# A gated attention and feed-forward block: new instruction orders on four engines, first and last tile in row halves, and the offset's product first in each down product

## The chip, the cores and the metric

The kernel runs on one core of a Trainium2 chip. The metric is device time in microseconds (us) of one execution. Three runs of the kernel before took 75.23, 75.17 and 74.64 us, a median of 75.17. One further execution was profiled; all rows below are from it. Its engines are named as the profile names them: PE (TensorE matmul; PEld its weight loads), DVE (VectorE), ACT (ScalarE), POOL (GpSimd), and SP, which here only issues transfers.

## The reference, cut to what matters

```
x = x + tanh(g_xattn) * xattn(layernorm(x), ctx)      # x, ctx: (4, 256, 256)
x = x + tanh(g_ffn)   * ffn(layernorm(x))

xattn(x, w):   # per row of 128 (x) and per 128x128 block (w): scale by amax to fp8, back to f32, then
    einsum('emk,enk->emn', xq, wq)
ffn(x):        # w_gate, w_up (1024, 256), w_down (256, 1024): ternary by their mean absolute value
    h = silu(bit_linear(x, w_gate)) * bit_linear(x, w_up)    # bit_linear: rows of x rounded to 8 bits
    h = ln_weight * h * rsqrt(mean(h*h) + eps)
    return bit_linear(h, w_down)                             # rows of h rounded to 8 bits
```

## The kernel before, in words

The 1024 rows of `x` are cut into eight tiles of 128 rows, T = 8: tile t is half j = t % 2 of batch b = t // 2. Every step is a small function of the kernel, defined once for the engine that can run it; the order of the calls, written out by hand at the end of each engine's block, is the order in which that engine works. Nothing else sets the order: each instruction waits on semaphores (`wait_ge`) for what it needs, and whatever stands behind it on the same engine waits too.

The work has four stages. **Loading and attention** (tiles in halves of four, index i or HT): DVE takes mean and variance of a tile (`x_stats`, `x_aggr`); `centre_x` subtracts the mean; `x_amaxes`, `root_1`, `x_max` and `x_invert` make the scales, `scale_x` (POOL, 128x1024) applies them, and `halve_x`, `small_x`, `low_x` split the result into three fp8 parts that PE turns and adds (`turn_x`). The context goes the same way: `ctx_amax`, `turn_ctx_max`, `ctx_column_max`, `ctx_diagonal`, `spread_ctx_max`, `ctx_clip`, `ctx_invert`, then `scale_ctx` on POOL (128x1024), `halve_ctx`, `small_ctx`, `low_ctx`, `turn_ctx`. `attn(t)` is the product; `add_attn(t)` on DVE scales it by `gain` (`attn_gain` on POOL) and adds it to `x`, giving `x1`. **Weights**: `abs_sum` (ACT), `weight_sum` (PE), `weight_scale` and `weight_invert` (DVE), `round_weights`, `ternary`, `turn_weights` (PE), `move_weights`. **Gate and up**: per tile `x1_stats`, `x1_aggr`, `centre_x1`, then per batch `row_amax2`, `root_2` (POOL), `row_max2`, `row_invert2`, `quant_2`, `turn_q2`, `move_q2`, `row_scales`; per tile `gate` and `up` on PE, `gate` on ACT (silu), `gated` on DVE, which writes h. **Down**: `square_sum` (ACT), `weigh_h` (h times `lnw`, on POOL or DVE), `h_amax`, `root_3` (POOL), `row_max3`, `row_invert3`, `quant_3`, `turn_q3`, `move_q3`, `down` on PE, `down_gains`, and `residual` (DVE) or `scale_down` with `add_x1`, which give y.

`down(t)` adds, to the eight products of the turned h with the turned weights, a ninth that takes off an offset which the quantised h carries (`unbias` times the column sums `wd_sum`); before, that one is the last of the nine. Its bank in PSUM is free when the tile before it in that bank has been read (`down_wait`). Transfers: SP loads tile 0 of x, batch 1, half of the context, the two gates, batches 2 and 3, the other half of the context, the three weights and `lnw`, in this order; ACT loads tile 1. All results leave through SP, the last batch as two tiles.

Of the kernel before, what the change touches and what calls it, by code (L numbers as in the profile page):

```python
# [8 lines left out]
F32 = mybir.dt.float32  # L9
# [4 lines left out]
P = 128  # L14
# [25 lines left out]
def flamingo_gated_block(  # L40
# [11 lines left out]
    B, S, D = x.shape  # L52
    F = w_gate.shape[0]
    J = S // P
# [15 lines left out]
    with ExitStack() as stack:  # L70
# [232 lines left out]
        def wait_y(eng, t):  # L303
            shared = t in Y_SHARED
            eng.wait_ge(s_yp if shared else s_y, sum((m in Y_SHARED) == shared for m in range(t + 1)))

        @block.sync
        def _(sp):
            def load_x(b):
                sp.dma_start(x_sb[:, b * J:(b + 1) * J, :], x_v[:, b]).then_inc(d_x[b], 16)  # L310

            def load_x_tile(j):
                sp.dma_start(x_sb[:, j, :], x_v[:, 0, j]).then_inc(d_x[0], 16)
# [18 lines left out]
            load_x_tile(0)  # L332
            load_x(1)
# [16 lines left out]
            sp.wait_ge(s_out, 16 * (B - 1 + J))  # L350

        @block.gpsimd
        def _(pool):
# [156 lines left out]

            root_1(0)
            scale_x(0)
            x_gains(0)
            scale_ctx(0)
            ctx_gain(0)
            centre_x(7)
            root_1(1)
            weight_unit(GATE)
# [4 lines left out]
            centre_x1(0)  # L523
            ctx_gain(1)
            x_gains(1)
            weight_unit(UP)
            attn_gain(2)
            weight_unit(DOWN)
            root_2(0)
            attn_gain(3)  # L530
# [3 lines left out]
            ternary(DOWN)  # L534
            row_scales(1)
            quant_2(1)
# [6 lines left out]
            weigh_h(1)  # L543
            root_2(3)
            centre_x1(7)
            root_3(1)
            weigh_h(2)
            weigh_h(3)
            row_scales(3)
            down_gains(0)  # L550
            root_3(2)
            down_gains(1)
            root_3(3)
            quant_3(1)
            root_3(4)
            weigh_h(5)
# [16 lines left out]
        def _(act):  # L573
            act.dma_start(x_sb[:, 1, :], x_v[:, 0, 1]).then_inc(d_x_second, 16)
# [124 lines left out]
            centre_x(0)  # L699
# [3 lines left out]
            halve_x(0)  # L703
            centre_x(4)
            gates_tanh()
            centre_x(5)
            abs_sum(GATE)
            move_x(0)
            centre_x(6)
            abs_sum(UP)  # L710
            ctx_diagonal(1)
            move_ctx(0)
            abs_sum(DOWN)
            round_weights(UP)
            move_weights(0)
            halve_ctx(1)
            halve_x(1)
            centre_x1(1)
            move_weights(2)
            move_weights(3)  # L720
# [7 lines left out]
            centre_x1(4)  # L728
            part_attn(7)
            centre_x1(5)  # L730
# [3 lines left out]
            quant_2(2)  # L734
            centre_x1(6)
            gate(2)
            move_weights(4)
# [7 lines left out]
            move_down_sums()  # L745
            move_q3(0)
            gate(5)
# [4 lines left out]
            move_q3(1)  # L752
            gate(7)
            quant_3(3)
            move_q3(2)
            scale_down(1)
            square_sum(6)
            move_q3(3)
            scale_down(2)
# [5 lines left out]
            move_q3(7)  # L765

        @block.vector
        def _(dve):
            def x_stats(t):
                if t % J == 0:  # L770
                    dve.wait_ge(d_x[t // J], 16)
                elif t == 1:
                    dve.wait_ge(d_x_second, 16)
                dve.bn_stats(bn[:, t, :], x_sb[:, t, :]).then_inc(s_bn, 1)  # L774
# [206 lines left out]

            def residual(t):
# [19 lines left out]
            x_stats(5)  # L1002
            x_aggr(4)
            ctx_column_max(0)
            small_x(0)
            x_aggr(5)
            x_stats(6)
            ctx_clip(0)
            x_aggr(6)
            ctx_invert(0)  # L1010
            low_x(0)
            ctx_amax(1)
            x_stats(7)
# [51 lines left out]
            row_amax2(2)  # L1065
            x1_stats(6)
            row_max2(2)
            add_attn(7)
            row_invert2(2)
            x1_aggr(6)  # L1070
            x1_stats(7)
            gated(1)
            h_amax(0)
            x1_aggr(7)
            gated(2)
            row_max3(0)
            move_q2(2)
            row_invert3(0)
            h_amax(1)
            row_amax2(3)  # L1080
            row_max3(1)
            row_max2(3)
            gated(3)
            row_invert3(1)
            row_invert2(3)
            move_weights(5)
            h_amax(2)
            gated(4)
            h_amax(3)
            row_max3(2)  # L1090
            move_q2(3)
            row_invert3(2)
            gated(5)
            row_max3(3)
            weigh_h(4)
            row_invert3(3)
# [19 lines left out]
            residual(5)  # L1116
            residual(6)
# [3 lines left out]
        def _(pe):  # L1121
# [149 lines left out]
            def down(t):  # L1271
                if t in SPLIT:
                    pe.wait_ge(s_q3Th[1], 1)
                else:
# [9 lines left out]
            turn_x(0)  # L1284
            weight_sum(GATE)
            turn_ctx_max(1)
# [3 lines left out]
            attn(0)  # L1290
            attn(1)
            turn_weights(0)
            turn_weights(1)
            weight_sum(DOWN)
            attn(2)
            attn(3)
            turn_weights(2)
# [8 lines left out]
            up(0)  # L1306
            attn(7)
            turn_q2(1)
            gate(1)
            up(1)  # L1310
            gate(2)
            turn_weights(4)
            up(2)
            turn_q2(2)
# [3 lines left out]
            turn_weights(5)  # L1318
# [5 lines left out]
            up(5)  # L1324
            down(0)
            gate(6)
            turn_q3(1)
            up(6)
            gate(7)
            turn_q3(2)  # L1330
            down(1)
            up(7)
            turn_q3(3)
            down(2)
# [30 lines left out]
```

## Time and profile before

| what | us |
|---|---|
| median of three runs | 75.17 (74.64 to 75.23) |
| the profiled execution's own time | 74.58 |
| its span, first to last instruction | 72.8 |
| DVE busy, in the span | 62.0 (85%) |
| POOL busy | 58.7 (81%) |
| ACT busy | 55.3 (76%) |
| PE busy | 49.1 (67%) |

So 1.78 us lie around the span. In the timeline a row gives the start (us from the span's start), the time that it took, the engine, the line of the kernel, the operation, output and input tiles with their shapes, and in brackets how long the engine had been idle and on what the wait ended. Instructions of one engine overlap a little: the next may start before the last has ended, so what one of a row costs its queue is the distance to the next start. A row of waits gives the engine, its line and output, what it waited for, and the total, the times and the longest. A row of the stretches gives start and end, its length, then for PE, PEld, DVE, ACT and POOL the busy time and the instructions.

### The profile page before, as it was taken

The page shows a single profiled execution, that of the slowest core. Times are in us where ns is not written, and L with a number is a line of the kernel's source. Part 1 is how long each engine was busy: PE and PEld are TensorE (multiplying, and loading weights), DVE is VectorE, ACT ScalarE, POOL GpSimd, SP SyncE. Part 2 cuts the span into 40 slices and gives each one's busy share as a digit, 9 for nine tenths or more (in the row PEclk, how much of TensorE's full clock was granted, in tenths as well). Part 3 has the DMA queues.
Part 4 walks back from the last instruction along what each step waited for, and adds up shares of the span by engine and source line. Part 5 has one row for each costly group of instructions (what it writes and reads, how often), then busy time and mean ns, then how long its engine had stood idle before and what let it go on. Part 6 is the DMA issues. An engine that isn't in the chain of part 4 may idle for free.

```text
span 72.8 us, 1386 instructions
## 1 busy us (share of the span) xinstructions
PE 49.1 (67%) x400; PEld 33.7 (46%) x400; DVE 62.0 (85%) x155; ACT 55.3 (76%) x84; POOL 58.7 (81%) x89
## 2 busy tenths in 40 slices
PE   0000248999899555546883896939999996959940
PEld 0000028879786464422230542616564744848920
DVE  0197999889789998989999999899999998997440
ACT  3370075998899999694799999999999999973300
POOL 6816838739899998989999998999999989559900
DMA  0889999999200000000000000000000000000185
GB/s 9 285 253 292 336 365 364 347 401 414 104 0 5 9 0 0 5 0 0 0 0 0 5 0 0 0 0 9 0 0 0 0 0 5 0 0 9 62 334 180
DMA packets 5003, 6.90 MB, mean 95 GB/s; under 512 B 260, under 2 KB 3844, under 8 KB 4996
## 3 DMA queue, kind: packets, MB, share of 16 engines
q1 hardware_dynamic: 4852, 6.69, 27.0%
q10 hardware_dynamic: 144, 0.13, 0.5%
q8 instruction: 3, 0.05, 0.3%
q14 instruction: 4, 0.03, 0.1%
HBM read 5.77 MB, written 1.05 MB: 94 GB/s over the span
## 4 chain that ended last, share of the span: by engine, by line
POOL 29%; PE 17%; issue 15%; DVE 15%; DMA 12%; SPq 4%; ACT 4%; POOLq 0%; DVEq 0%
DMA wg_sb<-in_L_ffn_w_gate_dram 12%; POOL hw L479 5%; DVE amax L960 5%; DVE h L948 4%; PE ps_u L1227 4%; PE ps_d L1278 4%; POOL m L448 3%; ACT w_junk L608 3%; POOL c_v L398 3%; POOL x_v L389 3%; PE ps_x L1278 2%; PE ps_g L1227 2%; POOL x1c L452 2%; PE ps_spare L1256 2%; POOL w_tern L508 2%
## 5 line engine op out<-in xcount | busy, mean ns | idle before, releaser
L479 POOL TENSOR_TENSOR hw<-h,lnw 128x1024 f32<-128x1024 f32 x6 | 14.2, 2364 | 0.3 <-DVE m L966 0.2
L948 DVE SCALAR_TENSOR_TENSOR h<-ps_u,row_scale,silu 128x1024 f32<-128x1024 f32 x8 | 10.2, 1278 | 0.4 <-issue 0.4
L667 ACT ACTIVATE silu<-ps_g,row_scale 128x1024 f32<-128x1024 f32 x8 | 8.9, 1111 | 1.1 <-PE ps_g L1227 1.1
L1227 PE MATMUL ps_u<-wuT,q2T 128*128 128x512 f16 x32 | 8.2, 377 | 2.3 <-DVE h L948 2.1
L960 DVE TENSOR_REDUCE amax<-hw 128x1 f32<-128x1024 f32 x8 | 9.7, 1207 | 0.0
L1227 PE MATMUL ps_g<-wgT,q2T 128*128 128x512 f16 x32 | 8.2, 379 | 1.4 <-ACT silu L667 1.4
L675 ACT ACTIVATE h_sq<-h 128x1025 f16<-128x1025 f32 x8 | 8.5, 1066 | 0.1
L1134 PE MATMUL ps_x<-ident_f,c_pmax 128*32 128x128 f32 x4 | 1.2, 414 | 8.7 <-DVE c_pmax L836 8.7
L1278 PE MATMUL ps_d<-wdT,q3T 128*128 128x256 f16 x48 | 6.2, 272 | 1.0 <-DVE y L985 0.7
L691 ACT ACTIVATE q3T<-ps_spare 128x512 f32<-128x512 f32 x8 | 4.9, 608 | 2.4 <-PE ps_spare L1256 2.4
L774 DVE BATCH_NORM_STATS2 bn<-x_sb 128x6 f32<-128x256 f32 x8 | 3.1, 409 | 3.3 <-DMA x_sb<-in_x_dram 3.3
L398 POOL TENSOR_TENSOR c_v<-ctx_sb,c_inv 128x1024 f32<-128x1024 f32 x2 | 4.1, 2046 | 1.5 <-DVE c_inv L854 1.5
L1256 PE MATMUL ps_spare<-ident,q 128*128 128x128 f16 x64 | 4.9, 219 | 0.6 <-POOL q L497 0.6
L1227 PEld LDWEIGHTS ps_u<-wuT,q2T 128*128 128x128 f16 x32 | 2.6, 96 | 5.9 <-issue 3.9
L1278 PEld LDWEIGHTS ps_d<-wdT,q3T 128*128 128x128 f16 x48 | 4.4, 97 | 2.1 <-issue 1.3
L1227 PEld LDWEIGHTS ps_g<-wgT,q2T 128*128 128x128 f16 x32 | 2.7, 97 | 5.0 <-issue 2.7
L1256 PEld LDWEIGHTS ps_spare<-ident,q 128*128 128x128 f16 x64 | 4.0, 98 | 1.9 <-POOL q L497 1.1
L1201 PE MATMUL ps_spare<-ident,w_tern 128*128 128x128 f16 x48 | 4.2, 250 | 0.8 <-ACT wgT L627 0.8
L389 POOL TENSOR_TENSOR x_v<-xc,x_inv 128x1024 f32<-128x1024 f32 x2 | 3.8, 1900 | 1.1 <-DVE x_inv L802 1.0
L497 POOL TENSOR_SCALAR q<-hw,inv 128x1024 f32<-128x1024 f32 x3 | 3.4, 1117 | 1.6 <-DVE inv L972 1.6
L683 ACT ACTIVATE q<-hw,inv 128x1024 f32<-128x1024 f32 x4 | 4.6, 1154 | 0.0
L1201 PEld LDWEIGHTS ps_spare<-ident,w_tern 128*128 128x128 f16 x48 | 3.8, 114 | 1.8 <-DVE w_tern L877 1.2
(129 smaller groups left out, 156.6 us busy)
## 6 DMA issues: line engine op xcount, KB each, us to landing
ctx_sb<-in_ctx_dram SPq DMA_DIRECT2D x2, 512.0 KB, 5.5
wg_sb<-in_L_ffn_w_gate_dram SPq DMA_DIRECT2D x1, 1024.0 KB, 8.4
wu_sb<-in_L_ffn_w_up_dram SPq DMA_DIRECT2D x1, 1024.0 KB, 10.9
wd_sb<-in_L_ffn_w_down_dram SPq DMA_DIRECT2D x1, 1024.0 KB, 11.7
x_sb<-in_x_dram SPq DMA_DIRECT2D x3, 256.0 KB, 4.6
out_dram<-y SPq DMA_DIRECT2D x3, 256.0 KB, 2.0
lnw<-in_L_ffn_ln_weight_dram SPq DMA_DIRECT2D x1, 512.0 KB, 9.8
out_dram<-y SPq DMA_DIRECT2D x2, 128.0 KB, 2.1
```

Source lines behind the costliest of these rows:

```text
L389: pool.tensor_tensor(x_v8[:, ts, :].rearrange("p t (k d) -> p t k d", k=K), xc[:, ts, :].rearrange("p t (k d) -> p t k d", k=K), x_inv[:, ...
L398: pool.tensor_tensor(c_v8[:, cs, :].rearrange("p r (k d) -> p r k d", k=K), ctx_sb[:, cs, :].rearrange("p r (k d) -> p r k d", k=K), c_inv ...
L479: pool.tensor_tensor(hw[:, t % HW_BUFS, :], h[:, t % 3, 0:F], lnw[:, :], ALU.mult).then_inc(s_hw[t], 1)
L667: act.activation(silu[:, t % 2, :], ps_g[:, :], ACT.Silu, scale=row_scale[:, t, GATE:GATE + 1]).then_inc(s_silu, 1)
L675: act.activation(h_sq[:, :], h[:, t % 3, :], ACT.Square, scale=Q_UNIT * F**-0.5, accum_out=sumsq[:, t:t + 1]).then_inc(s_sumsq, 1)
L691: act.activation(q3T[:, t % 2].rearrange("p c m -> p (c m)").bitcast(F32), spare[t % 2], ACT.Copy).then_inc(s_q3T[t], 1)
L948: dve.scalar_tensor_tensor(h[:, t % 3, 0:F], ps_u[:, :], row_scale[:, t, UP:UP + 1], silu[:, t % 2, :], ALU.mult, ALU.mult).then_inc(s_h, 1)
L960: dve.tensor_reduce(amax3[:, t:t + 1], hw[:, t % HW_BUFS, :], AX.X, ALU.max, apply_absolute_value=True).then_inc(s_amax3, 1)
L1201: last = pe.transpose(ps_wT[n][:, c * P:(c + 1) * P], src, ident[:, :])
L1227: last = pe.matmul(ps[:, c * BANK:(c + 1) * BANK], q2T[:, (t // J) % 2, t % J, k, :], wT[:, k, c * BANK:(c + 1) * BANK], start=(k == 0), s ...
L1256: last = pe.transpose(ps_q3T[t % 2][:, c * P:(c + 1) * P], low_half(q3[:, t % 2, c * P:(c + 1) * P]), ident[:, :])
L1278: pe.matmul(ps_down[t], q3T[:, t % 2, c, :], wdT[:, c, :], start=(c == 0), stop=False)
```

## The change

Five things are changed.

1. The two tiles of batch 0 are each loaded as two transfers of 64 rows, one from SP and one from ACT, and the wait for each is for both. SP issues one more transfer ahead of batch 1, and ACT one more ahead of its table load.
2. The last tile of the output leaves as two transfers of 64 rows, from SP and from ACT.
3. In `down(t)` the offset's product is the first of the nine, behind `down_wait`, and the wait for the turned h follows it.
4. Two steps change engine: `centre_x(0)` goes from ACT to POOL, `move_q3(7)` from ACT to DVE, where it stands between `residual(5)` and `residual(6)`. `centre_x1(0)` and `centre_x1(1)` change places between POOL and ACT.
5. The orders of POOL, ACT, DVE and PE are new in the first two thirds of the program. From `residual(0)` on DVE's order is the old one but for `move_q3(7)`; POOL's from `weigh_h(5)` on, ACT's from `quant_3(5)` on and PE's from `turn_q3(4)` on are as before but for what 2 to 4 change.

```diff
             def load_x_tile(j):
-                sp.dma_start(x_sb[:, j, :], x_v[:, 0, j]).then_inc(d_x[0], 16)
+                sp.dma_start(x_sb[0:P // 2, j, :], x_v[0:P // 2, 0, j]).then_inc((d_x[0], d_x_second)[j], 16)
...
             load_x_tile(0)
+            load_x_tile(1)
             load_x(1)
...
-            for j in range(J):
-                wait_y(sp, T - J + j)
-                sp.dma_start(out_v[:, B - 1, j], y[:, T - J + j, :]).then_inc(s_out, 16)
+            wait_y(sp, T - 2)
+            sp.dma_start(out_v[:, B - 1, 0], y[:, T - 2, :]).then_inc(s_out, 16)
+            wait_y(sp, T - 1)
+            sp.dma_start(out_v[0:P // 2, B - 1, 1], y[0:P // 2, T - 1, :]).then_inc(s_out, 16)
...
-            act.dma_start(x_sb[:, 1, :], x_v[:, 0, 1]).then_inc(d_x_second, 16)
+            for j in range(J):
+                act.dma_start(x_sb[P // 2:P, j, :], x_v[P // 2:P, 0, j]).then_inc((d_x[0], d_x_second)[j], 16)
...
+            wait_y(act, T - 1)
+            act.dma_start(out_v[P // 2:P, B - 1, 1], y[P // 2:P, T - 1, :]).then_inc(s_out, 16)
...
             def down(t):
...
-                    pe.wait_ge(s_q3T[t], 1)
-                    down_wait(t)
-                for c in range(FC // 2 if t in SPLIT else 0, FC):
-                    pe.matmul(ps_down[t], q3T[:, t % 2, c, :], wdT[:, c, :], start=(c == 0), stop=False)
-                pe.matmul(ps_down[t], unbias[:, :], wd_sum[:, :], start=False, stop=True).then_inc(s_dmm, 1)
+                down_wait(t)
+                pe.matmul(ps_down[t], unbias[:, :], wd_sum[:, :], start=True, stop=False)
+                pe.wait_ge(s_q3T[t], 1)
+                for c in range(FC):
+                    last = pe.matmul(ps_down[t], q3T[:, t % 2, c, :], wdT[:, c, :], start=False, stop=(c == FC - 1))
+                last.then_inc(s_dmm, 1)
```

The orders are lists of calls. Three places matter here. The first is DVE where the scales of the second half of x are done (`x_inv`), with the ternary weights (`w_tern`) and the attention sums (`x1`) around them. Before:

```order
L871 RECIPROCAL w_inv<-w_mean 128x1
L802 RECIPROCAL x_inv<-x_m 128x12
L848 TENSOR_SCALAR c_m<-ps_x 128x8
L894 SCALAR_TENSOR_TENSOR x1<-ps_u,gain,x_sb 128x128 x2
L900 SCALAR_TENSOR_TENSOR x1<-ps_u,gain,x1 128x128 x2
L854 RECIPROCAL c_inv<-c_m 128x8
```

Now:

```order
L877 RECIPROCAL w_inv<-w_mean 128x1
L808 RECIPROCAL x_inv<-x_m 128x12
L883 TENSOR_SCALAR w_tern<-w_int 128x2048
L900 SCALAR_TENSOR_TENSOR x1<-ps_u,gain,x_sb 128x128 x2
L906 SCALAR_TENSOR_TENSOR x1<-ps_u,gain,x1 128x128 x2
L854 TENSOR_SCALAR c_m<-ps_x 128x8
L912 BN_STATS bn2<-x1 128x6
L860 RECIPROCAL c_inv<-c_m 128x8
```

The ternary of the gate weights stands right behind `x_inv` (before, it stood ahead of it), and `c_m` and `c_inv` of the second half of the context have moved behind the first attention sum.

The second place is POOL between the scaling of the second half of the context (`c_v8`) and the rounding of the down weights (`w_int`); `ve2` and `m2` are `root_2(0)`. Before:

```order
L398 TENSOR_TENSOR c_v8<-ctx_sb,c_inv 128x1024
L420 TENSOR_TENSOR gain<-c_gain,x_gain 128x8
L452 TENSOR_SCALAR x1c<-x1,mv2 128x256
L407 TENSOR_SCALAR c_gain<-c_m,tanh_g 128x8
L413 TENSOR_TENSOR x_gain<-x_m,x_inv 128x8
L427 TENSOR_SCALAR w_unit<-w_mean 128x1
L420 TENSOR_TENSOR gain<-c_gain,x_gain 128x8
L427 TENSOR_SCALAR w_unit<-w_mean,tanh_g 128x1
L446 TENSOR_SCALAR ve2<-mv2 128x2
L448 TENSOR_TENSOR m2<-ve2,half 128x2
L420 TENSOR_TENSOR gain<-c_gain,x_gain 128x8
L435 TENSOR_SCALAR w_int<-wd_sb,w_inv 128x2048
```

Now:

```order
L400 TENSOR_TENSOR c_v8<-ctx_sb,c_inv 128x1024
L422 TENSOR_TENSOR gain<-c_gain,x_gain 128x8
L429 TENSOR_SCALAR w_unit<-w_mean 128x1 x2
L409 TENSOR_SCALAR c_gain<-c_m,tanh_g 128x8
L415 TENSOR_TENSOR x_gain<-x_m,x_inv 128x8
L429 TENSOR_SCALAR w_unit<-w_mean,tanh_g 128x1
L422 TENSOR_TENSOR gain<-c_gain,x_gain 128x8 x2
L454 TENSOR_SCALAR x1c<-x1,mv2 128x256
L448 TENSOR_SCALAR ve2<-mv2 128x2
L450 TENSOR_TENSOR m2<-ve2,half 128x2
L437 TENSOR_SCALAR w_int<-wd_sb,w_inv 128x2048
```

Both `gain` of batches 2 and 3 and the centring of a tile (`x1c`) now stand between `x_gain` and `m2`; the gate's `w_unit` has come in from above.

The third place is DVE where it waits for that `m2`. Before:

```order
L818 TENSOR_SCALAR x_parts<-x_parts 128x1024
L920 TENSOR_REDUCE amax2<-x1c 128x2
L894 SCALAR_TENSOR_TENSOR x1<-ps_u,gain,x_sb 128x128 x2
L900 SCALAR_TENSOR_TENSOR x1<-ps_u,gain,x1 128x128 x2
L927 TENSOR_SCALAR m2<-amax2,m2 128x1 x2
L906 BN_STATS bn2<-x1 128x6
L933 RECIPROCAL inv2<-m2 128x4
L910 BN_AGGR mv2<-bn2 128x2
```

Now:

```order
L824 TENSOR_SCALAR x_parts<-x_parts 128x1024
L900 SCALAR_TENSOR_TENSOR x1<-ps_u,gain,x_sb 128x128 x2
L906 SCALAR_TENSOR_TENSOR x1<-ps_u,gain,x1 128x128 x2
L926 TENSOR_REDUCE amax2<-x1c 128x2
L912 BN_STATS bn2<-x1 128x6
L933 TENSOR_SCALAR m2<-amax2,m2 128x1 x2
L916 BN_AGGR mv2<-bn2 128x2
L939 RECIPROCAL inv2<-m2 128x4
```

The statistics (`bn2`) of tile 2 now come before the step that needs POOL's `m2`, not after it.

## Rows read from the trace of the kernel before

**Rows 1.** Stretches: 30 to 46 us; busy us of PE, PEld, DVE, ACT, POOL.

```profile
30.00:46.00 16.00, 11.10 (x64) 4.69 (x64) 15.38 (x44) 14.28 (x25) 15.04 (x23) 1.00 0.00 1
```

**Rows 2.** Waits of DVE, 20.2 to 60.4 us, all but the first.

```profile
...
DVE h L948 <- issue: 0.4, 1, 0.4
DVE amax L920 <- POOL x1c L452: 0.4, 1, 0.4
DVE m L927 <- POOL m L448: 0.3, 1, 0.3
```

**Rows 3.** Batch 1 of x: timeline of SP, of DVE; landings of line L310.

```profile
1.15 0.42 SPq L310 DMA_DIRECT2D x_sb<-in_x_dram  x1
...
4.07 0.41 DVE L774 BATCH_NORM_STATS2 bn<-x_sb 128x6 f32<-128x256 f32 x1
...
DMA to landing us min/median/max: 2.9/4.6/4.9
```

**Rows 4.** Timeline of POOL, 19.7 to 31 us.

```profile
19.74 1.90 POOL L389 TENSOR_TENSOR x_v<-xc,x_inv 128x1024 f32<-128x1024 f32 x1
21.70 1.90 POOL L398 TENSOR_TENSOR c_v<-ctx_sb,c_inv 128x1024 f32<-128x1024 f32 x1
23.56 0.71 POOL L420 TENSOR_TENSOR gain<-c_gain,x_gain 128x8 f32<-128x8 f32 x1
...
26.56 0.65 POOL L413 TENSOR_TENSOR x_gain<-x_m,x_inv 128x8 f32<-128x8 f32 x1
27.30 0.19 POOL L427 TENSOR_SCALAR w_unit<-w_mean 128x1 f32<-128x1 f32 x1
27.57 0.20 POOL L420 TENSOR_TENSOR gain<-c_gain,x_gain 128x8 f32<-128x8 f32 x1
...
28.37 0.71 POOL L448 TENSOR_TENSOR m<-ve,half 128x2 f32<-128x2 f32 x1
29.06 0.20 POOL L420 TENSOR_TENSOR gain<-c_gain,x_gain 128x8 f32<-128x8 f32 x1
29.36 1.98 POOL L435 TENSOR_SCALAR w_int<-wd_sb,w_inv 128x2048 int16<-128x2048 f32 x1
```

**Rows 5.** Timeline of DVE, 19 to 31 us.

```profile
19.34 0.23 DVE L802 RECIPROCAL x_inv<-x_m 128x12 f32<-128x12 f32 x1
...
23.52 0.69 DVE L877 TENSOR_SCALAR w_tern<-w_int 128x2048 f16<-128x2048 int16 x1
...
26.46 0.68 DVE L818 TENSOR_SCALAR x_parts<-x_parts 128x1024 fp8e4<-128x1024 fp8e4 x1
...
29.12 0.34 DVE L927 TENSOR_SCALAR m<-amax,m 128x1 f32<-128x1 f32 x2 [0.35 <-POOL m L448]
29.37 0.42 DVE L906 BATCH_NORM_STATS2 bn<-x 128x6 f32<-128x256 f32 x1
29.70 0.16 DVE L933 RECIPROCAL inv<-m 128x4 f32<-128x4 f32 x1
...
29.92 0.59 DVE L894 SCALAR_TENSOR_TENSOR x<-ps_u,gain,x_sb 128x128 f32<-128x128 f32 x2
```

**Rows 6.** Timeline of POOL, 45 to 53 us.

```profile
45.55 0.48 POOL L452 TENSOR_SCALAR x1c<-x,mv 128x256 f32<-128x256 f32 x1
...
46.52 4.46 POOL L479 TENSOR_TENSOR hw<-h,lnw 128x1024 f32<-128x1024 f32 x2
...
51.70 0.57 POOL L484 TENSOR_TENSOR m<-sumsq,half 128x1 f32<-128x1 f32 x1
```

**Rows 7.** Timeline of DVE: the largest weighted h of tile 2.

```profile
49.11 1.21 DVE L960 TENSOR_REDUCE amax<-hw 128x1 f32<-128x1024 f32 x1
```

**Rows 8.** Timeline of DVE: a copy, a wait near the end; landings of L349.

```profile
48.54 0.66 DVE L882 COPY wdT<-ps_spare 128x1024 f16<-128x1024 f16 x1
...
69.02 0.48 DVE L985 SCALAR_TENSOR_TENSOR y<-ps_d,down_gain,x 128x256 f32<-128x256 f32 x1 [0.94 <-PE ps_d L1279]
...
DMA to landing us min/median/max: 1.9/2.1/2.2
```

More of the change, by code:

```diff
@@ L509, in ternary @@
                                    ALU.max).then_inc(s_wtern[w], 1)
+            centre_x(0)
             root_1(0)
+            x_gains(0)
             scale_x(0)
-            x_gains(0)
             scale_ctx(0)
-            ctx_gain(0)
             centre_x(7)
             root_1(1)
-            weight_unit(GATE)
+            ctx_gain(0)
             attn_gain(0)
@@ L522, in _ @@
             attn_gain(1)
-            centre_x1(0)
+            weight_unit(GATE)
+            weight_unit(UP)
             ctx_gain(1)
             x_gains(1)
-            weight_unit(UP)
+            weight_unit(DOWN)
             attn_gain(2)
-            weight_unit(DOWN)
+            attn_gain(3)
+            centre_x1(1)
             root_2(0)
-            attn_gain(3)
             round_weights(DOWN)
@@ L543, in _ @@
             weigh_h(1)
+            centre_x1(7)
             root_2(3)
-            centre_x1(7)
             root_3(1)
             weigh_h(2)
+            root_3(2)
             weigh_h(3)
+            down_gains(0)
             row_scales(3)
-            down_gains(0)
-            root_3(2)
-            down_gains(1)
             root_3(3)
@@ L703, in _ @@
             halve_x(0)
+            gates_tanh()
             centre_x(4)
-            gates_tanh()
             centre_x(5)
+            centre_x(6)
             abs_sum(GATE)
             move_x(0)
-            centre_x(6)
+            ctx_diagonal(1)
             abs_sum(UP)
-            ctx_diagonal(1)
             move_ctx(0)
-            abs_sum(DOWN)
             round_weights(UP)
             move_weights(0)
+            abs_sum(DOWN)
             halve_ctx(1)
             halve_x(1)
-            centre_x1(1)
             move_weights(2)
+            centre_x1(0)
             move_weights(3)
@@ L728, in _ @@
             centre_x1(4)
+            centre_x1(5)
             part_attn(7)
-            centre_x1(5)
             move_q2(1)
@@ L752, in _ @@
             move_q3(1)
+            move_q3(2)
             gate(7)
+            scale_down(1)
             quant_3(3)
-            move_q3(2)
-            scale_down(1)
             square_sum(6)
+            scale_down(2)
             move_q3(3)
-            scale_down(2)
             quant_3(5)
@@ L980, in quant_3, with move_q3 @@
                                   ALU.add).then_inc(s_q3[t], 1)
+            def move_q3(t):
+                dve.wait_ge(s_q3p, t + 1)
+                if t >= 2:
+                    dve.wait_ge(s_dmm, t - 1)
+                dve.tensor_copy(q3T[:, t % 2].rearrange("p c m -> p (c m)").bitcast(F32),
+                                spare[t % 2]).then_inc(s_q3T[t], 1)
             def residual(t):
@@ L1080, in _ @@
             row_amax2(3)
+            gated(3)
             row_max3(1)
             row_max2(3)
-            gated(3)
+            move_weights(5)
+            row_invert2(3)
+            h_amax(2)
             row_invert3(1)
-            row_invert2(3)
-            move_weights(5)
-            h_amax(2)
             gated(4)
-            h_amax(3)
             row_max3(2)
             move_q2(3)
+            h_amax(3)
             row_invert3(2)
+            row_max3(3)
             gated(5)
-            row_max3(3)
+            row_invert3(3)
             weigh_h(4)
-            row_invert3(3)
             residual(0)
@@ L1116, in _ @@
             residual(5)
+            move_q3(7)
             residual(6)
@@ L1290, in _ @@
             attn(0)
+            turn_weights(0)
             attn(1)
-            turn_weights(0)
+            attn(2)
             turn_weights(1)
+            turn_weights(2)
+            attn(3)
             weight_sum(DOWN)
-            attn(2)
-            attn(3)
-            turn_weights(2)
             turn_weights(3)
@@ L1306, in _ @@
             up(0)
+            turn_q2(1)
             attn(7)
-            turn_q2(1)
             gate(1)
             up(1)
+            turn_weights(4)
             gate(2)
-            turn_weights(4)
+            turn_q2(2)
             up(2)
-            turn_q2(2)
+            turn_weights(5)
             gate(3)
@@ L1324, in _ @@
             up(5)
+            gate(6)
             down(0)
-            gate(6)
             turn_q3(1)
+            turn_q3(2)
             up(6)
             gate(7)
-            turn_q3(2)
             down(1)
             up(7)
+            down(2)
             turn_q3(3)
-            down(2)
             turn_q3(4)
```

69 lines of the change are left out of this document (32 added, 37 removed).

## The prediction

> **What bounds the kernel now.** I read the page's busy times first: no engine is at its limit over the whole span (DVE 85%, POOL 81%, ACT 76%), so the question is which wait ends last in each stage. In the stretch from 30 to 46 us DVE is busy for 15.38 of 16.00 us and POOL for 15.04 [rows 1]: both queues are full at once, and what stands in them in which order is what matters. Then DVE's own waits from its first attention sum (20.3 us) to its last gated tile: behind that first sum and up to 60.4 us there are three, 0.4 for the centred tile 7 from POOL, 0.3 for POOL's `root_2(0)`, and 0.4 on nothing that the profile shows [rows 2]. So in 40 us a new order of DVE can win back about 1.1 us and no more, unless instructions become shorter, whereas any new wait there is lost. Last I read POOL's timeline: from 19.74 on it goes from one instruction to the next without a real gap [rows 4].
>
> The same rows show that POOL and DVE get in each other's way. The small `gain` at 23.56 took 0.71 us, the same operation at 29.06 took 0.20 [rows 4]; during the first DVE ran `w_tern`, from 23.52 to 24.21 [rows 5], and `gain` ended at 24.27. `x_gain` took 0.65 and ended at 27.21 [rows 4], just behind DVE's `x_parts`, which ended at 27.14 [rows 5]. I read it as POOL being held while DVE runs such an instruction.
>
> **The change part by part**, against the profiled execution (74.58 us, of which 72.8 are span).
>
> *Start.* SP now issues one transfer more ahead of batch 1. An issue takes 0.42 us [rows 3], so batch 1 goes out at 1.57 in place of 1.15. Before, it landed 2.9 us after issue, at 4.05, and DVE took tile 2 at 4.07 [rows 3], so at once. If the landing follows the issue, everything behind comes 0.4 later; if the same bytes set the pace, since batch 0 and 1 together are no larger than before, nothing changes. That DVE gains is unlikely, because tile 2 stands behind tile 1, whose transfers are issued no earlier than before. Bounds 0 and +0.4; I take **+0.1**, nearer to the first, since all these transfers queue on the same engines right away. ACT's additional issue and later table load are covered: ACT has no work before the first mean. `centre_x(0)` on POOL is covered too, POOL being idle then.
>
> *`w_tern` behind `x_inv`.* `x_v` on POOL began 0.40 after `x_inv` had begun (19.74 against 19.34) [rows 4, 5]. Now an instruction like `w_tern` (0.69) [rows 5] follows `x_inv` (0.23) directly, and holding POOL until it ends would put `x_v` at 19.34 + 0.23 + 0.69, at most 0.5 late, and `c_v` behind it. DVE itself loses nothing, as `w_tern` stood ahead of `x_inv` before. What POOL loses here it can partly make up, because its small operations behind `c_v` ended with DVE's `x_parts` anyway [rows 4, 5]. This is the +0.1 in the next term.
>
> *`root_2(0)` later in POOL's queue.* From `x_gain`'s end to `m`, POOL had a `w_unit` (0.27 from start to start: 27.30 to 27.57), a `gain`, another `w_unit` and `ve` [rows 4]. Now one `w_unit` is gone (it stands earlier), and a second `gain` (0.30, as 29.06 to 29.36) [rows 4] and a centring of a tile (0.48) [rows 6] have come in: 0.30 + 0.48 - 0.27 = +0.51. DVE's `m` step, which began at 29.12 on POOL's `m` [rows 5], goes to 29.63. In DVE's queue the statistics of tile 2 (0.33: 29.37 to 29.70) [rows 5] now stand ahead of that step, in the wait. From that step to the next attention sum it was 0.80 (29.12 to 29.92) [rows 5], and is now 0.47. The sum begins at 30.10, against 29.92: +0.2, with the +0.1 from above **+0.3**. Bounds: if `m` is ready when DVE asks, the 0.35 of waiting [rows 5] is gone, -0.35; if the ternary of the up weights, which DVE now runs while POOL has `c_v`, also holds POOL for its whole 0.69 [rows 5], +0.2 and +0.7, so +0.9. I take the value between, nearest to the row of `m` itself.
>
> *`centre_x1(7)` ahead of `root_2(3)`.* It ended DVE's wait of 0.4 [rows 2]; now it comes earlier in POOL's queue and the wait falls, **-0.35**. What is late next: `h_amax(2)` (49.11) [rows 7] needs `weigh_h(2)`, the first of the two at 46.52 (4.46 together, so ready at 48.75) [rows 6]. POOL's `w_int` starts behind `m`, without the `gain` between: +0.51 - 0.30 + 0.1 + 0.1 (start) = +0.4, and with POOL full in between [rows 1] `weigh_h(2)` ends at 49.15. DVE would ask at 49.11 + 0.1 + 0.3 - 0.35 = 49.16. So the gain just goes through, with no more behind it: bounds -0.35 and 0 (all of it eaten by POOL).
>
> *`root_3(2)` ahead of `weigh_h(3)`* delays that product by 0.57 [rows 6]. Its user on DVE, `h_amax(3)`, also stands two small steps later now. Bounds 0 and +0.6; I take **+0.1**, nearer to 0 for these steps. That ACT centres tile 5 before it scales tile 7's product, and that PE turns weights and quantised rows one place earlier, moves waits among engines which are not the last: 0.
>
> *End.* `move_q3(7)` on DVE: a copy out of PSUM took 0.66 there for as many bytes per row [rows 8], and DVE waited 0.94 for PE at this place [rows 8], so it is covered: 0. If this cover were gone, the 0.66 would be on the path, since the last down product needs it. The offset's product first: each tile still has nine products, and `down_wait` stands ahead of all of them; only where PE waits for the turned h, and not for its bank, one product of nine slips into the wait. At the end PE runs from one tile to the next: 0. Last output in halves: whole tiles landed 1.9 to 2.2 us after issue [rows 8]; two issues side by side may save or cost 0.3: 0.
>
> Sum: 0.1 + 0.3 - 0.35 + 0.1 = +0.15, say +0.2, so 74.8 us for an execution like the profiled one. That execution was 0.6 below the median of the runs (75.17), to which I apply the same difference: **75.4 us**.
>
> **Rivals.**
>
> *POOL held by DVE, slower.* Both `w_tern` fall into POOL's two 128x1024 products in the new order, and each costs POOL its length. It decides at `c_v`: if it ends more than 0.9 later than the 23.60 of before [rows 4], DVE's splitting of the context waits, `m` comes the whole +0.9 late, and POOL, full up to 46 us [rows 1], hands 0.9 on to `weigh_h(2)`: 49.65, so DVE's `h_amax(2)` is at +0.6. With half of `root_3(2)`'s 0.57 and the start's 0.1 that is +1.0: 76.2. For it: the stretched rows above. Against it: POOL's small operations there already wait for DVE, so some of it is no new loss. The Trainium skill, page "SBUF — State Buffer", section "Who interferes with whom", has the rule: DVE in its two-port modes and GpSimd lock a shared pair of ports, and whichever issues first holds it for the whole instruction. `gain`, issued 0.04 behind `w_tern`, agrees; by the rule DVE itself could also be the one held, behind a product of 1.90 [rows 4], which no row here shows.
>
> *The waits really go, faster.* POOL gets its short operations done in the gaps, `m` is there when DVE asks (-0.35), the wait for tile 7 goes (-0.35), and the unexplained 0.4 [rows 2] does not come again or half of it: -0.9, 74.3. For it: POOL had 3.0 us between `c_v`'s end and `x_gain`'s start [rows 4] with few instructions in them, so there is room once DVE's are placed otherwise. Against it: more now stands in front of `m` than before.
>
> *The halves cost their issue.* Batch 1 lands 0.4 later and DVE's whole chain with it: the sum with +0.4 for +0.1, 75.7. The Trainium skill, page "DMA: Bandwidth & Descriptors", section "Rules for kernel authors", speaks against this part: two transfers to disjoint partition halves are not worth it, as both run on the same 16 engines, and one transfer over 128 partitions should be used. By it the first tile would land no sooner, and the additional issue would be all that is left.
>
> **How the numbers follow.** Chances: the forecast 0.45, POOL held 0.25, the waits go 0.20, the halves 0.10. The forecast's own bounds run from -0.4 to +0.9 about the median, the rivals from 74.3 to 76.2, and where the unknown prices of the first rival add to those of the start it reaches 76.6: range **74.2 to 76.6**. A difference of about 1% (0.75 us) is what a measurement of this kernel can tell from none. Faster by more than that (below 74.4) is the second rival: 0.20. Slower by more (above 75.9) is the first and a twentieth of the others: 0.28. Between them 0.52.
>
> **What would show it.** Start: DVE's statistics of tile 2 at 4.1 (right) or at 4.5 (halves). POOL: `c_v` of the second half ending at 24.0 to 24.3, not 24.7. DVE: its `m` step of batch 0 at about 29.6 plus the start's shift, behind a wait on POOL; with no wait there the second rival holds. No wait for a centred tile near 46, and `h_amax(2)` within 0.2 of 49.2. From the last gated tile to the last store about the time of before. The prediction fails if PE or ACT ends a wait of DVE between 30 and 60 us, which none does now, or if an instruction on DVE grows longer beside POOL.

## The result and the profile after

| kernel | median, us | runs | ratio, with its 95% interval |
|---|---|---|---|
| before | 74.78 (74.26 to 75.23) | 15 | |
| changed | 75.27 (75.06 to 76.02) | 15 | 1.008 [1.005, 1.011] |

The change costs 0.49 us, 0.8%. The median is 0.13 below the 75.4 predicted, between the two bounds (74.4 and 75.9) to which the prediction gave 0.52. The profiled execution of the changed kernel took 75.91, which is 0.64 above its median; where that lies is shown below. Medians and ratios, here and below, leave out slow runs, those over 1.5% above the fastest of the same kernel (six of e12's twelve, one of e8's six).

Timelines of SP, DVE and ACT at the start of the changed kernel (start, time taken, in brackets the idle time ahead):

```profile
0.72 1.20 SPq L313 DMA_DIRECT2D x_sb<-in_x_dram  x2
1.96 0.59 SPq L310 DMA_DIRECT2D x_sb<-in_x_dram  x1
...
3.23 0.99 DVE L780 BATCH_NORM_STATS2 bn<-x_sb 128x6 f32<-128x256 f32 x2 [3.23 <-DMA x_sb<-in_x_dram]
...
4.91 0.43 DVE L780 BATCH_NORM_STATS2 bn<-x_sb 128x6 f32<-128x256 f32 x1 [0.61 <-DMA x_sb<-in_x_dram]
...
8.24 1.16 DVE L842 TENSOR_REDUCE c_pmax<-ctx_sb 128x8 f32<-128x1024 f32 x1
...
14.24 1.91 ACT L613 ACTIVATE w_junk<-wg_sb 128x2048 f16<-128x2048 f32 x1 [0.49 <-DMA wg_sb<-in_L_ffn_w_gate_dram]
```

Batch 1 was issued at 1.96, against 1.15 [rows 3], and landed 2.95 later, as before. Tile 2 is at 4.91, against 4.07: the whole chain is 0.84 late. `c_pmax`, DVE's scan of the first half of the context, is used below as the point from which stretches are measured, because no transfer is waited for on DVE behind it; before, it began at 7.38. The last row is what sets this execution apart: ACT waited for the gate weights, which landed 9.1 behind their issue. In e3 (below), with the same start and the same orders, they landed 8.3 behind it, and the same row began at 13.72, without a wait.

Timelines of DVE and POOL around the first scales of the second half:

```profile
19.92 0.16 DVE L872 TENSOR_SCALAR w_mean<-ps_d 128x1 f32<-128x1 f32 x1 [0.34 <-PE ps_d L1158]
...
20.19 0.21 DVE L808 RECIPROCAL x_inv<-x_m 128x12 f32<-128x12 f32 x1
20.32 0.63 DVE L883 TENSOR_SCALAR w_tern<-w_int 128x2048 f16<-128x2048 int16 x1
21.30 0.61 DVE L900 SCALAR_TENSOR_TENSOR x<-ps_u,gain,x_sb 128x128 f32<-128x128 f32 x2 [0.35 <-PE ps_u L1198]
...
29.65 0.69 DVE L926 TENSOR_REDUCE amax<-x1c 128x2 f32<-128x512 f32 x1 [0.29 <-POOL x1c L454]
...
34.24 0.34 DVE L933 TENSOR_SCALAR m<-amax,m 128x1 f32<-128x1 f32 x2 [0.16 <-POOL m L450]
...
49.80 1.19 DVE L966 TENSOR_REDUCE amax<-hw 128x1 f32<-128x1024 f32 x1
...
23.14 2.17 POOL L400 TENSOR_TENSOR c_v<-ctx_sb,c_inv 128x1024 f32<-128x1024 f32 x1 [0.44 <-DVE c_inv L860]
...
27.74 0.65 POOL L415 TENSOR_TENSOR x_gain<-x_m,x_inv 128x8 f32<-128x8 f32 x1
...
29.91 0.71 POOL L450 TENSOR_TENSOR m<-ve,half 128x2 f32<-128x2 f32 x1
```

Because of the late weights DVE waits for the next sum in ACT's and PE's queues, that of the up weights (`w_mean`, 0.34), and PE's first attention product is late too (0.35). DVE's wait for POOL's `m` of batch 0 [rows 2] has become one of 0.29 for the centred tile, one step ahead of it, and there is a new wait of 0.16 for the `m` of batch 1. The stretch of [rows 1] is as full as it was:

```profile
30.00:46.00 16.00, 11.88 (x87) 6.20 (x86) 15.48 (x49) 13.90 (x25) 15.12 (x21) 0.97 0.01 2
```

The end, on SP and ACT (h of tile 7 had begun at 61.33, y of tile 7 at 70.97 for 0.48):

```profile
71.48 0.52 SPq L351 DMA_DIRECT2D out_dram<-y  x1
...
71.48 0.54 ACTq L771 DMA_DIRECT2D out_dram<-y  x1
```

From the end of that y to the end of the span it is 74.1 - 71.45 = 2.65; before it was 72.8 - 70.48 = 2.32. (The spans are given to 0.1 us.)

### The profile page after: what moved, and what is told of

It reads as the page before. It is cut to its first block, busy times and chain, and to the rows that moved or that the text cites. A ratio compares the mean times of both kernels' runs of the same rounds, so it can differ in the third digit from the quotient of the medians.

```text
span 74.1 us, 1381 instructions
## 1 busy us (share of the span) xinstructions
PE 50.8 (68%) x400; PEld 34.8 (47%) x400; DVE 63.1 (85%) x156; ACT 54.3 (73%) x82; POOL 58.4 (79%) x90
## 4 chain that ended last, share of the span: by engine, by line
DVE 31%; PE 20%; issue 15%; DMA 12%; POOL 8%; SPq 5%; ACT 3%; DVEq 0%; POOLq 0%
DMA wg_sb<-in_L_ffn_w_gate_dram 12%; DVE h L954 7%; DVE amax L966 6%; DVE x L906 4%; PE ps_u L1241 4%; PE ps_d L1291 4%; PE ps_u L1162 4%; DVE x L900 3%; PE ps_spare L1270 3%; PE ps_x L1291 2%; POOL m L450 2%; SPq L310 2%; ACT w_junk L613 2%; POOL c_gain L409 2%; DVE bn L912 2%
## 5 line engine op out<-in xcount | busy, mean ns | idle before, releaser
L481 POOL TENSOR_TENSOR hw<-h,lnw 128x1024 f32<-128x1024 f32 x6 | 13.4, 2240 | 0.0
L696 ACT ACTIVATE q3T<-ps_spare 128x512 f32<-128x512 f32 x7 | 4.1, 600 | 1.4 <-PE ps_spare L1270 1.4
L491 POOL TENSOR_SCALAR down_gain<-m,inv,w_unit 128x1 f32<-128x1 f32 x8 | 4.7, 590 | 0.0
```

What stands on the lines that cost most here:

```text
L481: pool.tensor_tensor(hw[:, t % HW_BUFS, :], h[:, t % 3, 0:F], lnw[:, :], ALU.mult).then_inc(s_hw[t], 1)
L491: pool.tensor_scalar(down_gain[:, t:t + 1], m3[:, t, 0:1], inv3[:, t, 1:2], w_unit[:, DOWN:DOWN + 1], ALU.mult, ALU.mult).then_inc(s_dgain, 1)
```

## The experiments

The theory: the row halves cost their issue, at the start +0.8 and at the end +0.3, and the new orders give about half of it back. The main rival: the orders cost the time, by `root_2(0)` standing later in POOL's queue. Ratios are against runs of the kernel before on the same chip. Times are those of the profiled execution: when `c_pmax` began, from there to the start of h of tile 7 ("to h 7"), and from the end of the last y to the end of the span.

| kernel | median | ratio, interval | `c_pmax` | to h 7 | end |
|---|---|---|---|---|---|
| before | 74.78 | | 7.38 | 52.96 | 2.32 |
| changed | 75.27 | 1.008 [1.005, 1.011] | 8.24 | 53.09 | 2.65 |
| e1 whole x | 74.58 | 1.000 [0.997, 1.004] | 7.59 | 52.40 | 2.67 |
| e2 before, halves of x | 75.09 | 1.007 [1.003, 1.011] | 8.32 | 53.12 | 2.32 |
| e3 whole output | 74.97 | 1.007 [1.004, 1.009] | 8.30 | 52.41 | 2.35 |
| e4 both whole | 74.18 | 0.994 [0.991, 0.997] | 7.36 | 52.41 | 2.28 |
| e5 ternary first | 74.74 | 1.000 [0.997, 1.004] | 7.47 | 53.01 | 2.28 |
| e6 units early | 73.84 | 0.989 [0.983, 0.995] | 7.61 | 51.94 | 2.32 |
| e7 tile 7 late | 74.62 | 1.000 [0.996, 1.003] | 7.62 | 52.75 | 2.31 |
| e8 offset last | 73.94 | 0.989 [0.984, 0.994] | 7.25 | 52.39 | 2.31 |
| e9 extra issue | 76.23 | 1.021 [1.016, 1.025] | 9.50 | 52.44 | 2.32 |
| e10 ternary between | 74.73 | 1.000 [0.997, 1.003] | 7.27 | 52.79 | 2.30 |
| e11 mean early | 73.74 | 0.989 [0.985, 0.993] | 7.57 | 51.87 | 2.31 |
| e12 late batch 1 | 74.96 | 1.005 [1.001, 1.010] | 8.30 | 52.37 | 2.30 |

The stretch to h 7 is the sharpest of these: six kernels with the changed orders (e1, e3, e4, e8, e9, e12) have it between 52.37 and 52.44, whatever their start. So the changed kernel's 53.09 holds 0.68 of its one execution, the late weights (e2's 53.12 holds a wait of 0.20 for the gate weights' sum), and the orders are worth 52.41 - 52.96 = -0.55. The mean granted TensorE clock is not the same in these executions (1.000 before, 0.954 to 0.977 in the six), but it does not show in the stretch: e9 at 0.954 and e3 at 0.977 have 52.44 and 52.41, and e6 and e11, at 0.953 and 1.000, differ by 0.07.

### Which part costs: e1 to e4

```diff
-            load_x_tile(1)               # e1, e4: tile 0 from SP, tile 1 from ACT, both whole
-                act.dma_start(x_sb[P // 2:P, j, :], ...)
+            act.dma_start(x_sb[:, 1, :], x_v[:, 0, 1]).then_inc(d_x_second, 16)
-            sp.dma_start(out_v[0:P // 2, B - 1, 1], ...)      # e3, e4
-            act.dma_start(out_v[P // 2:P, B - 1, 1], ...)
+            sp.dma_start(out_v[:, B - 1, 1], y[:, T - 1, :]).then_inc(s_out, 16)
```

e2 is the kernel before with the first of these edits the other way round.

> The changed kernel, with the two tiles of batch 0 loaded whole as before (tile 0 from SP, tile 1 from ACT). Theory (the halves cost their issue, and that shift is carried to the end): batch 1 is issued at about 1.15 again in place of 1.96, DVE's statistics of tile 2 begin at 4.1 in place of 4.9, and the time falls by 0.6 to 0.8 us, to 0.99 to 1.00 of the kernel before. Rival (the new orders cost it, the start's shift is taken up by later waits): tile 2 at 4.1 all the same, but the time stays at 1.005 to 1.01 of the kernel before.

> The kernel before, with nothing of the change but the two tiles of batch 0 in row halves from SP and ACT. Theory (the halves' issue is carried to the end): tile 2's statistics at about 4.9, and +0.6 to +0.8 us, 1.008 to 1.011 of the kernel before. Rival (the orders cost the time): tile 2 at 4.9, but later waits take up the shift, and the time is within 0.3 us of the kernel before, below 1.004.

> The changed kernel, with the last tile of the output leaving as one transfer from SP. Theory (two issues of 64 rows cost more than one of 128): from the end of y of tile 7 to the end of the span 2.3 us in place of 2.65, the time 0.2 to 0.35 us lower than the changed kernel's, so 1.003 to 1.006 of the kernel before. Rival (the two issues run side by side and cost nothing, the 0.33 being one execution's scatter): no difference, 1.008.

> The changed kernel with both ends whole as before: what is left of the change is the new orders, the two moved steps and the offset's product first. Theory (both ends' halves cost it all): -0.9 to -1.1 us against the changed kernel, 0.993 to 0.997 of the kernel before, the new orders being worth 0.2 to 0.5 us of gain. Rival (the orders cost 0.3 to 0.5 us, as root_2(0) stands later on POOL): 1.004 to 1.006 of the kernel before.

By the ratios the halves of x cost 0.5 to 0.9 us: e2 against before 0.7% (0.52), the changed kernel against e1 0.8% (0.6), e3 against e4 1.2% (0.9); by the traces `c_pmax` at 8.24 to 8.32 against 7.25 to 7.62, +0.82 between the means of three halved and seven whole profiles (before, e1, e4 to e8). The halves of the output cost 0.3 in the traces (2.65 and 2.67 against 2.28 to 2.35), by the ratios 0.15% against e3 and 0.6% between e1 and e4; the runs alone would not fix it. The transfers say the same: the last tile landed 1.9 behind its issue as a whole (e3, e4), and ACT's half of it 2.2 to 2.3 (the changed kernel, e1). What is left of the change (e4) is 0.6% faster than before: the rival falls. SP in e4, start and end:

```profile
0.72 0.38 SPq L313 DMA_DIRECT2D x_sb<-in_x_dram  x1
1.16 0.42 SPq L310 DMA_DIRECT2D x_sb<-in_x_dram  x1
...
69.95 0.33 SPq L350 DMA_DIRECT2D out_dram<-y  x1
```

Whole tiles were issued in 0.33 to 0.45, those of 64 rows in 0.52 to 0.58 (the second on ACT in 0.85 to 0.87), and batch 1 behind halves in 0.58 to 0.59 in place of 0.42. The Trainium skill, page "DMA: Bandwidth & Descriptors", section "Rules for kernel authors", advises one transfer over all partitions, not two halves. The runs agree: DVE began the first tile at 3.23 in all three halved kernels and at 3.07 to 3.58 in the eleven whole ones, so at best 0.35 is won there, and it is lost at batch 1.

### Why the halves cost at the start: e9, e12

```diff
             load_x_tile(0)
+            sp.dma_start(x_extra[0:P // 2, :], x_v[0:P // 2, 0, 1]).then_inc(d_x_extra, 16)   # e9
+            sp.wait_ge(s_ident, 3)                                                           # e12
             load_x(1)
```

> The changed kernel with both ends whole, and one more transfer on SP between tile 0 and batch 1: 64 rows of tile 1 into a buffer that nothing reads. Theory (what the halves cost is the time that SP takes to issue a transfer of 64 rows ahead of batch 1, not a later landing of tile 0 or 1): the issue takes 0.57, batch 1 is issued at 1.75, DVE's statistics of tile 2 begin at 4.6 to 4.7, DVE's scan of the context 0.5 to 0.6 later than the 7.4 of the version with both ends whole, and the time rises by 0.5 to 0.6 us, to 1.001 to 1.003 of the kernel before. Rival (the halves cost it by their landings, tile 0 and 1 each waiting for two queues): batch 1 is issued late, but its landing is not, and the time stays at 0.990 to 0.995.

> The changed kernel with both ends whole, and on SP a wait ahead of the load of batch 1, for a constant that POOL has set at about 1.7: no transfer more than before, only batch 1 and what stands behind it on SP issued 0.7 to 0.8 later. Theory (when batch 1 is issued decides when tile 2 is there, whatever was issued ahead of it): batch 1 issued at 1.85 to 1.95, tile 2's statistics 2.9 later, at 4.75 to 4.9, DVE's scan of the context at 8.1 to 8.3, the time 0.6 to 0.8 us above the version with both ends whole, 1.002 to 1.005 of the kernel before. Rival (the additional transfers ahead of batch 1 hold it, by sharing the DMA engines): nothing shares them now, so it lands within 2.4 us of its issue, tile 2 at 4.2 to 4.4, the time at most 0.3 above, 0.994 to 0.998.

DVE's wait for tile 2, first in e9, then in e12:

```profile
6.17 0.43 DVE L778 BATCH_NORM_STATS2 bn<-x_sb 128x6 f32<-128x256 f32 x1 [1.75 <-DMA x_sb<-in_x_dram]
```

```profile
1.75 0.33 SPq L310 DMA_DIRECT2D x_sb<-in_x_dram  x1
...
4.97 0.43 DVE L775 BATCH_NORM_STATS2 bn<-x_sb 128x6 f32<-128x256 f32 x1 [0.64 <-DMA x_sb<-in_x_dram]
```

e12 issues nothing more, only later: batch 1 at 1.75, tile 2 3.2 behind it, `c_pmax` at 8.30 as in the halved kernels, and 0.5% above before where e4 is 0.6% below. So a later issue of batch 1 is by itself enough for a shift of this size. It does not account for all of it in e12: batch 1 went out 0.59 later than in e4 and landed about 1.0 later, as its way to landing was 3.2 and not 2.8. e9 missed both expectations: its issue took 0.53 and batch 1 went out at 1.74, as expected, but landed 4.4 later, and the kernel lost 2 us against e4. In the changed kernel, with the same number of bytes as before, batch 1 did not lose that. Why one redundant load held it so long stays open, as does the spread of all twelve runs of e12 (74.43 to 76.24, with a median of 75.50).

### Where the orders' gain comes from: e5, e10, e7, e8

All are e4 with one edit.

```diff
+            ternary(GATE)          # e5: here
             weight_scale(UP)
             weight_invert(UP)
+            ternary(GATE)          # e10: here
             x_invert(1)
-            ternary(GATE)
...
+            root_2(3)              # e7, on POOL
             centre_x1(7)
-            root_2(3)
...
-                pe.matmul(ps_down[t], unbias[:, :], wd_sum[:, :], start=True, stop=False)    # e8: last of the nine
```

> The changed kernel with both ends whole, and on DVE the ternary of the gate weights back ahead of x_invert(1), right behind their rounding. Theory (the orders' gain comes from x_inv standing earlier, which lets POOL start x_v sooner): x_inv at about 19.5 in place of 18.88, POOL's x_v at 19.85 in place of 19.25, DVE's m step of batch 0 at 29.4 to 29.6 in place of 29.07, and the time 0.3 to 0.5 us above the version with both ends whole, so 0.999 to 1.001 of the kernel before. Rival (the gain comes from the attention sums, which on DVE have the same work ahead of them in both orders, POOL's start being absorbed): no difference, 0.993 to 0.996.

> The changed kernel with both ends whole, and on DVE the ternary of the gate weights one place earlier, between weight_invert(UP) and x_invert(1): the inverse of the up weights, which ACT waits for, stays where it is, and only x_inv, which POOL waits for, comes later. Theory (POOL's chain from x_inv to m is what the earlier start is worth): x_inv 0.6 later from the scan of the context, x_v 0.6 later, m step of batch 0 0.4 to 0.6 later, time +0.35 to +0.6 against the version with both ends whole, 0.998 to 1.001. Rival (ACT's rounding of the up weights, held up with it in the earlier run, is what DVE waited for): time +0 to +0.15, 0.990 to 0.995.

> The changed kernel with both ends whole, and on POOL centre_x1(7) back behind root_2(3). Theory (moving it ahead was worth the wait that it ended): DVE waits 0.3 to 0.5 for it near 45 and the time is 0.2 to 0.35 us above the version with both ends whole, 0.997 to 0.999 of the kernel before. Rival (POOL's product of tile 2's h is late all the same, so the wait only moves): the wait shows, but the time is within 0.1 us, 0.993 to 0.996.

> The changed kernel with both ends whole, and in each down product the offset's product last again, behind the eight others. Theory (PE goes from tile to tile without a wait at the end, and elsewhere the down product is not what DVE waits for): within 0.1 us of the version with both ends whole, 0.993 to 0.996. Rival (the offset's product slips into the wait for the turned h of the last tiles): DVE's waits for the last two y grow from 0.29 and 0.50 by 0.1 to 0.2 together, the time rises by 0.1 to 0.2 us, 0.996 to 0.998.

DVE in e4, and POOL behind it:

```profile
18.88 0.21 DVE L802 RECIPROCAL x_inv<-x_m 128x12 f32<-128x12 f32 x1
19.00 0.63 DVE L877 TENSOR_SCALAR w_tern<-w_int 128x2048 f16<-128x2048 int16 x1
19.55 0.60 DVE L894 SCALAR_TENSOR_TENSOR x<-ps_u,gain,x_sb 128x128 f32<-128x128 f32 x2
...
21.14 0.79 DVE L877 TENSOR_SCALAR w_tern<-w_int 128x2048 f16<-128x2048 int16 x1
...
29.07 0.34 DVE L927 TENSOR_SCALAR m<-amax,m 128x1 f32<-128x1 f32 x2
...
48.24 1.19 DVE L960 TENSOR_REDUCE amax<-hw 128x1 f32<-128x1024 f32 x1
...
19.25 2.12 POOL L390 TENSOR_TENSOR x_v<-xc,x_inv 128x1024 f32<-128x1024 f32 x1 [1.64 <-DVE x_inv L802]
21.37 2.31 POOL L399 TENSOR_TENSOR c_v<-ctx_sb,c_inv 128x1024 f32<-128x1024 f32 x1
```

`x_inv` stands 0.46 earlier than in [rows 5], at the same `c_pmax`, and the first attention sum follows `w_tern` at once, 0.77 earlier than the 20.32 of before, where DVE waited 0.73 for PE. Putting the ternary back costs 0.60 in the stretch to h 7 (e5), and 0.38 when only `x_inv` is pushed (e10), so POOL's chain from `x_inv` is the larger part; the other 0.22 goes by the up weights, whose inverse came late too in e5:

```profile
21.94 0.69 DVE L877 TENSOR_SCALAR w_tern<-w_int 128x2048 f16<-128x2048 int16 x1 [0.47 <-ACT w_int L617]
```

e7 brings the wait for tile 7 back and loses 0.34:

```profile
46.03 0.69 DVE L920 TENSOR_REDUCE amax<-x1c 128x2 f32<-128x512 f32 x1 [0.29 <-POOL x1c L453]
```

Together 0.60 + 0.34 = 0.94; the orders give 0.55, so their other effects cost about 0.4. The rows of before and of e4 place the gain, without a run for each part. `x_inv` is 0.46 earlier. The way from it to DVE's m step is 0.41 longer (10.19, against 9.78): on POOL, the way from `x_inv` to the end of `c_v` took 0.54 more, that from there to the end of `x_gain` 0.49 less, and that from there to the start of `m` 0.36 more. From the m step to the next attention sum DVE needs 0.46 in place of 0.80 [rows 5], as the statistics have gone ahead of it. So that sum is 0.39 earlier. Behind it another 0.18 is won, less than e7's 0.34; the new wait of 0.16 for the `m` of batch 1, which e4 has too, is as long as the difference. e8 gives 52.39 to h 7 and 0.32 and 0.50 of waiting for the last two y, where e4 has 0.29 and 0.50: the place of the offset's product is worth nothing here. Its lower ratio does not tell against this: its first tile came 0.11 earlier in the profile, and it ran on another chip than e4.

### A better version: e6, e11

```diff
             attn_gain(0)           # POOL, e6 and e11
+            weight_unit(GATE)
+            weight_unit(UP)
             scale_x(1)
             scale_ctx(1)
             attn_gain(1)
-            weight_unit(GATE)
-            weight_unit(UP)
...
+            weight_scale(GATE)     # DVE, e11 alone
+            weight_invert(GATE)
             x_amaxes(1)
-            weight_scale(GATE)
-            weight_invert(GATE)
```

> The changed kernel with both ends whole, and on POOL the units of the gate and the up weights ahead of scale_x(1), where POOL waits 1.64 us, in place of behind attn_gain(1), where the two took 0.95 beside DVE's fp8 splitting. Theory (small operations of POOL are held there by DVE, and POOL's queue sets x1c and m): the two units take 0.2 each ahead of x_v, m is ready 0.5 to 0.9 earlier, DVE's wait of 0.29 for x1c is gone, and the time is 0.25 to 0.4 us below the version with both ends whole, 0.989 to 0.991 of the kernel before. Rival (what follows on POOL waits for the same DVE instructions, so it is held all the same): c_gain and x_gain end where they did, at about 26.8, and the time stays at 0.994.

> The changed kernel with both ends whole and the units of the gate and the up weights ahead of scale_x(1) on POOL, and besides on DVE the scale and the inverse of the gate weights ahead of x_amaxes(1), where DVE waits 0.29 for POOL's centred tile 7. Theory (the two fill the wait): x_inv 0.2 earlier from the scan of the context (11.3 in place of 11.52), the time 0.1 to 0.25 us below the 73.84 of the version with the units early, 0.985 to 0.988 of the kernel before. Rival (DVE then waits for PE's sum of the gate weights, which come last from memory): a wait of 0.2 to 0.3 there, no gain, 0.989.

POOL in e4, where the two units stand beside DVE's splitting, and then in e6:

```profile
23.93 0.95 POOL L428 TENSOR_SCALAR w_unit<-w_mean 128x1 f32<-128x1 f32 x2
24.98 1.20 POOL L408 TENSOR_SCALAR c_gain<-c_m,tanh_g 128x8 f32<-128x8 f32 x1
26.15 0.65 POOL L414 TENSOR_TENSOR x_gain<-x_m,x_inv 128x8 f32<-128x8 f32 x1
```

```profile
17.97 1.33 POOL L428 TENSOR_SCALAR w_unit<-w_mean 128x1 f32<-128x1 f32 x2
...
24.11 0.85 POOL L408 TENSOR_SCALAR c_gain<-c_m,tanh_g 128x8 f32<-128x8 f32 x1
24.91 0.20 POOL L414 TENSOR_TENSOR x_gain<-x_m,x_inv 128x8 f32<-128x8 f32 x1
...
28.05 0.71 POOL L449 TENSOR_TENSOR m<-ve,half 128x2 f32<-128x2 f32 x1
```

`x_gain` ends 1.9 earlier from `c_pmax`, `m` is 0.5 earlier, and of DVE's waits between 20.2 and 60.4 only that on nothing known is left:

```profile
DVE h L948 <- issue: 0.4, 1, 0.4
```

The stretch to h 7 is 0.47 shorter than e4's: the theory holds, though the two units took 1.33 in their gap and not 0.4, and POOL's later small steps took part of the gain back (two `gain` 1.25 in place of 0.35). e11 met neither expectation: DVE did not wait for the sum, but `x_inv` came 11.52 behind `c_pmax`, where e6 has 11.53, and h 7 is 0.07 earlier, too little for the runs to tell. Both are 1.1% faster than before, where the changed kernel is 0.8% slower. That they beat e4's orders is shown by the traces; the runs do not part them, since e8, which has e4's stretch, had 73.94 beside e6's 73.84, and its profile began 0.36 earlier at `c_pmax`.

## Why the prediction came out where it did

That the predicted time was met is luck: misses of both signs cancelled. Start and end were too cheap by 0.7 and 0.3, the orders too dear by 0.6, and the base was 0.39 too high: the 75.17 of three runs is 74.78 over fifteen. The difference predicted was +0.2, the one measured +0.49; the traced terms add to 0.82 - 0.55 + 0.33 = +0.60.

- **Start, mis-sized.** Taken +0.1, bounds 0 and +0.4; measured +0.82. The step that failed is "nearer to the first, since all these transfers queue on the same engines right away": batch 1 lands 2.8 to 3.2 behind its own issue in before, the changed kernel, e1, e2, e4 and e12. The upper bound failed as well: it priced one issue by a row of 256 KB in 128-row form (0.42), while one of 64 rows took 0.57, and tile 0's own issue grew too (0.38 to 0.57), so batch 1 went out 0.81 later. The rival that the halves cost their issue had the mechanism, with half the price, and a chance of 0.10.
- **`w_tern` behind `x_inv`, wrong in sign.** "DVE itself loses nothing" ended the step too early: what stood ahead of `x_inv` was gone, so `x_inv` came 0.46 sooner. The feared hold of POOL is there: in e4 `x_v` took 2.12 and `c_v` 2.31, in place of 1.90 each [rows 4].
- **`root_2(0)`, right in its step, wrong in what came of it.** +0.51 from the end of `x_gain` to `m` was worked out; it is +0.36 in e4 (1.52 against 1.16). The way from the m step to the sum, put at 0.47, is 0.46. But the sum, put +0.3 late, came 0.39 early, because `x_inv` came early and `x_gain` followed `c_v` sooner. Predicted was DVE's m step at 29.6 plus the start's shift, so 30.5, behind a wait on POOL; it came at 30.65 (where the late weights hold part), with no wait of its own: that stands one step earlier, at `x1c`.
- **`centre_x1(7)`, right.** No wait near 46; e7 puts its worth at 0.34. POOL did not eat it: `h_amax(2)` is at 48.24 in e4, against the 49.2 named (49.80 in the changed kernel, its start 0.86 late).
- **End.** `move_q3(7)` is covered, as argued: it took 0.69, and DVE's wait of 0.94 [rows 8] is 0.29. The offset's product costs nothing (e8). The halves were taken as 0 and cost 0.33, the edge of the bound given.
- **The rivals.** POOL held, to 76.2, came in its mechanism and not in its cost. Its sign was `c_v` ending more than 0.9 later than the 23.60 of [rows 4]; the changed kernel's ended at 25.31, but by the start and the late weights. In e4, without these, the way from the start of `x_v` to the end of `c_v` is 0.57 longer (4.43 against 3.86), but `x_v` began 0.49 sooner, and `c_v` ended at 23.68. Of the waits that go, the one for `m` of batch 0 and the one for tile 7 went; the unexplained 0.4 stayed (0.39 in e4), and `x1c` and batch 1's `m` brought two new ones. The orders gave 0.55 of this rival's 0.9; that e4's 74.18 is so close to its 74.3 is owed to the base. Of the prediction's two signs of failing, one came: no wait of DVE between 30 and 60 us was ended by PE or ACT, but an instruction on DVE did grow beside POOL, the second `w_tern`, to 0.79 in e4 (0.64 in the changed kernel's own profile), against 0.69 [rows 5].

## What to carry to other kernels

When a load is split, count the issue time that every later transfer on that queue loses, because the load behind it can land no sooner than its own issue lets it. When instructions are reordered, follow the one that another engine waits for in both directions: what was taken from ahead of it is a gain, even where the engine that issues it has the same work. Small operations belong where their engine would wait anyway, rather than beside a neighbour that holds it, as e6 shows for two of them.

## What the hardware showed that was not expected

- A transfer of 64 rows took longer to issue than one of 128 rows of the same width: 0.52 to 0.87 against 0.33 to 0.45, on SP as on ACT. A transfer of 128 rows right behind one of 64 took 0.57 to 0.59.
- POOL also holds DVE. In e10 the second ternary took 1.16 in place of 0.69:

```profile
21.06 1.16 DVE L877 TENSOR_SCALAR w_tern<-w_int 128x2048 f16<-128x2048 int16 x1
...
19.77 1.90 POOL L390 TENSOR_TENSOR x_v<-xc,x_inv 128x1024 f32<-128x1024 f32 x1 [2.24 <-DVE x_inv L802]
```

It ended 0.55 behind the end of `x_v` (21.67); in e4, issued at 21.14, it ended 0.56 behind it (21.37). The Trainium skill, page "SBUF — State Buffer", section "Who interferes with whom", says that, with DVE in a two-port mode, whichever of the two takes the shared ports first holds them for its whole instruction. These rows agree for DVE as the one held, the case for which the prediction had no row.
- Executions differ mostly by when the first tile lands (3.07 to 3.58 where it is loaded whole); behind that, the six profiles with e4's orders repeat within 0.07 us in 52, and the changed kernel's, with its late weights, does not.
